# Layer 1 attention: weigh the rows of x3 first, multiply by the folded value matrix afterwards

**Trace summary.** The page is one execution under the profiler, slowest core; times in us unless marked ns, Lnnn a source line. Parts: engine busy times, 40 slices in busy tenths (PEclk is TensorE's granted clock), DMA queues, the critical chain, the costliest instruction groups (busy, mean ns, idle before and its releaser), DMA issues.

```text
span 430.7 us, 7702 instructions; the slowest of 8 cores (426.7 to 430.7 us)
## 1 busy us (share of the span) xinstructions
PE 403.5 (94%) x2833; PEld 295.1 (69%) x2840; DVE 304.3 (71%) x795; ACT 246.1 (57%) x596; POOL 102.1 (24%) x165
## 2 busy tenths in 40 slices
PE   5899999999999999998889889999999989998984
PEld 2775666666666656655567779788898877875752
DVE  2487769867687888867863355798898896684444
ACT  3324756575856756675673353765775773744540
POOL 1332101011010200005600243425525532303013
PEclk9999999999999999999998999999999998989998
DMA  7941000051000000509100201000000212000000
GB/s 203 318 135 49 2 2 2 1 86 27 2 0 2 2 0 2 137 12 326 41 3 10 90 1 26 11 16 0 2 0 2 62 51 66 2 0 2 0 0 24
DMA packets 7832, 18.48 MB, mean 43 GB/s; under 512 B 1821, under 2 KB 3252, under 8 KB 7156
## 3 DMA queue, kind: packets, MB, share of 16 engines
q1 hardware_dynamic: 7796, 18.00, 14.4%
HBM read 17.73 MB, written 0.26 MB: 42 GB/s over the span
## 4 chain that ended last, share of the span: by engine, by line
PE 81%; DVE 8%; ACT 4%; POOL 2%; DMA 2%; issue 2%; SPq 0%; POOLq 0%; DVEq 0%
PE a_ps_s L741 16%; PE a_ps_o L830 15%; PE a_ps_s L808 12%; PE t_ps_c L1405 7%; PE t_ps_w L1383 6%; PE t_ps_a L261 5%; ACT a_probs L925 2%; PE t_ps_w L1392 2%; DMA a_xt<-in_xt 2%; PE t_ps_h L1431 2%; PE t_ps_c L1451 1%; PE t_ps_x L1312 1%; DVE a_v_s L997 1%; PE l_ps L2009 1%; PE a_ps_s L327 1%
## 5 line engine op out<-in xcount | busy, mean ns | idle before, releaser
L925 ACT ACTIVATE a_probs<-a_probs,a_negmax 128x1024 f32<-128x1024 f32 (+7 forms) x128 | 97.9, 765 | 63.1 <-DVE a_negmax L983 62.3
L983 DVE CUSTOM_DVE_ANT_0 a_probs<-a_ps_s,a_hide 128x1024 f32<-128x1024 f32 (+7 forms) x128 | 88.7, 753 | 10.8 <-PE a_ps_s L808 10.6
L830 PE MATMUL a_ps_o<-a_probs,a_v_s 128*32 128x512 f32 (+3 forms) x768 | 72.5, 501 | 2.9 <-DVE a_v_s L997 2.9
L808 PE MATMUL a_ps_s<-a_qs,a_ks 64*128 64x512 f32 (+3 forms) x576 | 59.4, 351 | 1.0 <-DVE a_negmax L983 0.5
L808 PEld LDWEIGHTS a_ps_s<-a_qs,a_ks 64*128 64x128 f32 x576 | 46.4, 185 | 19.5 <-issue 14.6
L830 PEld LDWEIGHTS a_ps_o<-a_probs,a_v_s 128*32 128x32 f32 x768 | 20.7, 111 | 35.1 <-issue 28.1
L741 PE MATMUL a_ps_s<-a_x_hi,a_w_hi 128*128 128x512 f32 (+1 forms) x66 | 28.9, 438 | 4.4 <-DVE a_x_lo L604 4.4
L1549 ACT ACTIVATE t_pr<-t_ps_w,t_mx 128x78 f32<-128x78 f32 x128 | 28.7, 370 | 6.2 <-DVE t_mx L1673 6.1
L1405 PE MATMUL t_ps_c<-k_vw,t_pt 128*128 128x256 f32 (+1 forms) x140 | 31.4, 379 | 0.0
L261 PE MATMUL t_ps_a<-k_wc,t_heads 128*128 128x256 f32 x128 | 30.0, 381 | 0.0
L1405 PEld LDWEIGHTS t_ps_c<-k_vw,t_pt 128*128 128x128 f32 (+1 forms) x140 | 26.6, 190 | 4.5 <-issue 0.5
(11 more groups left out here) (235 smaller groups left out, 787.7 us busy)
## 6 DMA issues: line engine op xcount, KB each, us to landing
x_wkv<-in_wkv SPq DMA_DIRECT2D x3, 768.0 KB, 5.5
a_w<-in_a_w SPq DMA_DIRECT2D x8, 256.0 KB, 8.7
x_wkv<-in_w_t SPq DMA_DIRECT2D x2, 1024.0 KB, 12.9
a_wv<-in_a_wv SPq DMA_DIRECT2D x4, 256.0 KB, 9.6
x_wq_t<-in_wq_t SPq DMA_DIRECT2D x1, 1024.0 KB, 4.8
x_wout<-in_wout SPq DMA_DIRECT2D x1, 1024.0 KB, 7.7
k_wc<-in_wc SPq DMA_DIRECT2D x1, 1024.0 KB, 10.5
t_xb<-in_x SPq DMA_DIRECT2D x4, 256.0 KB, 3.3
```

Of the source, the lines that this page charges most:

```text
L808: mm = pe.matmul(ps_s[:, h, at:at + hi - lo], ks[rows, m % 2, a, keys], qs[m % 2][rows, b, lo:hi], start=(a, b) == (0, 0), stop=a == 1)
L830: mm = pe.matmul(ps_o[rows, lo:hi], v_s[:, i % 2, k, rows], probs[:, i % 2, c // 2, at:at + hi - lo], start=j == 0, stop=last)
L925: nc.scalar.activation(probs[:, i % 2, h, lo:lo + n], probs[:, i % 2, h, lo:lo + n], ACT.Exp, bias=negmax[:, m % 2, j, h:h + 1], scale=-1. ...
L983: nc.vector.tensor_tensor_reduce(probs[:, i % 2, h, lo:lo + n], ps_s[:, h, lo:lo + n], hide[:, 0:n], -DH ** -0.5, 3.4e38, ALU.add, ALU.min ...
```

**Old kernel.**

| what | us |
|---|---|
| time, median of 3 runs (lowest and highest) | 433.64 (432.39 to 488.02) |
| time of the profiled execution | 432.64 |
| its span on the slowest core | 430.7 |
| TensorE matmul busy | 403.5 (94% of the span) |
| TensorE weight load busy | 295.1 (69%) |
| VectorE busy | 304.3 (71%) |
| ScalarE busy | 246.1 (57%) |
| GpSimd busy | 102.1 (24%) |

**Reference program.**

```python
q = (y_all @ Wq + bq) / jnp.sqrt(jnp.asarray(dk, y_all.dtype))
k = y_all @ Wk + bk
v = y_all @ Wv + bv
scores = jnp.einsum('bid,bjd->bij', q, k)
causal = jnp.tril(jnp.ones((T, T), dtype=bool))
scores = jnp.where(causal, scores, -jnp.inf)
weights = jax.nn.softmax(scores, axis=-1)
ctx = jnp.einsum('bij,bjd->bid', weights, v)
return ctx @ Wo + bo
...
x = _layernorm(x + _L1_attn_ref(x, ...), axis=-1)
```

**Patch.**

`x3` is kept for all tiles in `keep.x3`, in place of the values `vw1v`. The per-tile `values` and their copies are dropped. After `turn_keys`, `weigh_rows` multiplies each tile's x3 (stationary, 128 x 128) by the transposed exponentials (128 moving columns), for both halves of the features, so the weighted rows come out transposed; ScalarE copies them to `c_t`, and `weigh_values` is two matmuls with `wvo`. In `token_stage_1` the next slot's `turn_probs` stands between the two. VectorE no longer waits for a buffer before it writes x3, and `score_keys` has a wait of its own for `x3t_out`. Pool's memset of the ones moves from turn 1 to turn 2. The wait of `turn_x2` for `vw_out` becomes one for `x3t_out`.

```diff
-        x3 = early.sb("t0_x3", [P, 2, D + 4])
...
-        def values_of(pe, n):
-            pe.wait_ge(x3t_out, n + 1)
-            for e in range(DC):
-                mm = pe.matmul(values_at(n), keep.x3t[:, e, n * P:(n + 1) * P], keep.wvo[:, e, :], start=e == 0, stop=e == DC - 1)
-            mm.then_inc(vw, 1)
-
-        def values_taken(act, n):
-            act.wait_ge(vw, n + 1)
-            nc.scalar.copy(keep.vw1v[:, n, :], values_at(n)).then_inc(vw_out, 1)
...
                 elif n >= 2:
-                    pe.wait_ge(vw_out, n - 1)
+                    pe.wait_ge(x3t_out, n - 1)
...
-                at(values, FORWARD)
...
             last(hidden, NT - 1)
+            layer_1.tensor.weigh_rows(pe, 0)
+            folding.tensor(pe, 2, 4)
             layer_1.tensor.weigh_values(pe, 0)
-            folding.tensor(pe, 2, 4)
...
-            last(values, NT - 3)
...
-                at(values_out, FORWARD)
...
             last(hidden_values, NT - 1)
+            layer_1.scalar.rows_weighed(act, 0)
             folding.scalar(act, 2, 4)
...
-            last(values_out, NT - 3)
...
-                if n >= 2:
-                    dve.wait_ge(own.picked, n - 1)
-                    dve.wait_ge(x3t, n - 1)
-                norm_apply(X3N, n, t, r3[:, t % 2, :], x3[:, t % 2, 4:D + 4])
+                norm_apply(X3N, n, t, r3[:, t % 2, :], keep.x3[:, n, 4:D + 4])
...
+        c_t = rooms["wc"].sb("l_c_t", [P, SLOTS, DC, P])
...
                 pe.wait_ge(sem["q_out"], s + 1)
+                pe.wait_ge(tail.x3t_out, KEYS[s] // P)
...
+            def weigh_rows(pe, s):
+
+                for e in range(DC):
+                    for i, (lo, hi) in enumerate(spans(KEYS[s])):
+                        if e == 0:
+                            pe.wait_ge(sem["pt_a_out"], spans_before(s) + i + 1)
+                        for k in range(lo, hi, P):
+                            mm = pe.matmul(ps_q[s][:, e * P:(e + 1) * P], keep.x3[:, k // P, 3 + e * P:3 + (e + 1) * P],
+                                           pt_a[s][:, k:k + P], start=k == 0, stop=k + P == KEYS[s])
+                mm.then_inc(sem["c_a"], 1)
+
+            @staticmethod
             def weigh_values(pe, s):
 
-                for i, (lo, hi) in enumerate(spans(KEYS[s])):
-                    pe.wait_ge(sem["pt_a_out"], spans_before(s) + i + 1)
-                    for k in range(lo, hi, P):
-                        mm = pe.matmul(ps_o[s], pt_a[s][:, k:k + P], keep.vw1v[:, k // P, :], start=k == 0, stop=k + P == KEYS[s])
+                pe.wait_ge(sem["c_out"], s + 1)
+                for e in range(DC):
+                    mm = pe.matmul(ps_o[s], c_t[:, s, e, :], keep.wvo[:, e, :], start=e == 0, stop=e == DC - 1)
                 mm.then_inc(sem["o_a"], 1)
...
+            def rows_weighed(act, s):
+                act.wait_ge(sem["c_a"], s + 1)
+                nc.scalar.copy(c_t[:, s].rearrange("p e n -> p (e n)"), ps_q[s]).then_inc(sem["c_out"], 1)
...
         step.project(pe, 1)
-        tail.values_of(pe, NT - 2)
         step.score_keys(pe, 1)
-        tail.values_of(pe, NT - 1)
         step.score(pe, 0)
         fold.taken(pe, fold.N - 3)
-        pe.wait_ge(tail.vw_out, NT)
         step.turn_keys(pe, 1)
+        step.weigh_rows(pe, 1)
+        step.turn_probs(pe, 0)
         step.weigh_values(pe, 1)
-        step.turn_probs(pe, 0)
...
-        tail.values_taken(act, NT - 2)
         step.load_exponential()
-        tail.values_taken(act, NT - 1)
         step.exponential_keys(act, 1)
         step.turned_keys(act, 1)
         step.exponentials(act, 0)
+        step.rows_weighed(act, 1)
         step.turned_probs(act, 0)
...
-            keep.vw1v = t.sb("k_vw1v", [P, NT, D])
+            keep.x3 = t.sb("k_x3", [P, NT, D + 4])
```

More of the change, by code:

```diff
@@ L1240, in token_stage_0 @@
         hs = early.sb("t0_hs", [P, 5, G])
-        x3_place = early.at
-        x3 = early.sb("t0_x3", [P, 2, D + 4])
         x2 = late.sb("t0_x2", [P, G, D])
@@ L1265, in token_stage_0 @@
         tail.own, tail.fold = own, folding
+        tail.x3t_out = x3t_out = t_.sem("t0_x3t_out")
         layer_1 = tail.steps = Layer1(nc, t_, keep, out, tail)
@@ L1296, in token_stage_0, with turned_at @@
         x3t = t_.sem("t0_x3t")
-        x3t_out = t_.sem("t0_x3t_out")
-        vw, vw_out = t_.sem("t0_vw"), t_.sem("t0_vw_out")
         first = start.N_VW
-        def values_at(n):
+        def turned_at(n):
             return ps_x[:, 0:D] if n < NT - 1 else ps_h[:, 1, 0:D]
@@ L1461, in turn_x3 @@
                 if n == NT - 2:
-                    pe.wait_ge(vw_out, n)
+                    pe.wait_ge(x3t_out, n)
                 for e in range(DC):
-                    mm = pe.transpose(values_at(n)[:, e * P:(e + 1) * P], x3[:, t % 2, 3 + e * P:3 + (e + 1) * P], ident[:])
+                    mm = pe.transpose(turned_at(n)[:, e * P:(e + 1) * P], keep.x3[:, n, 3 + e * P:3 + (e + 1) * P], ident[:])
                 mm.then_inc(x3t, 1)
-            def values(n, t):
-                values_of(pe, n)
             def turn(at, u):
@@ L1560, in turned_x3 @@
                 act.wait_ge(x3t, n + 1)
-                nc.scalar.copy(keep.x3t[:, :, n * P:(n + 1) * P], values_at(n).rearrange("p (e n) -> p e n", e=DC)).then_inc(x3t_out, 1)
+                nc.scalar.copy(keep.x3t[:, :, n * P:(n + 1) * P], turned_at(n).rearrange("p (e n) -> p e n", e=DC)).then_inc(x3t_out, 1)
             def turned_probs(n, t):
@@ L1575, in turned_probs @@
                     ins.then_inc(pt_out, 1)
-            def values_out(n, t):
-                values_taken(act, n)
             def turned_hidden(n, t):
@@ L1752, in x3_of @@
             def x3_of(n, t):
-                if n >= 2:
-                    dve.wait_ge(own.picked, n - 1)
-                    dve.wait_ge(x3t, n - 1)
-                norm_apply(X3N, n, t, r3[:, t % 2, :], x3[:, t % 2, 4:D + 4])
+                norm_apply(X3N, n, t, r3[:, t % 2, :], keep.x3[:, n, 4:D + 4])
             def pick(n, t):
                 dve.wait_ge(normed[X3N], n + 1)
-                own.pick(nc, dve, n, x3[:, t % 2, 4:D + 4])
+                own.pick(nc, dve, n, keep.x3[:, n, 4:D + 4])
             def turn(at, u):
@@ L1857, in turn @@
                     folding.clear_operands()
-                if u == 1:
-                    pool.wait_ge(start.weighed[0], start.weighed[1])
-                    nc.gpsimd.memset(x3[:, :, 3:4], 1.0).then_inc(ones, 1)
                 if u == 2:
                     start.taken(pool, start.N - 1)
+                    nc.gpsimd.memset(keep.x3[:, :, 3:4], 1.0).then_inc(ones, 1)
                     nc.gpsimd.memset(own.rows[:, :, 3:4], 1.0).then_inc(own.ones, 1)
@@ L1882, in _ @@
             layer_1.pool.add_row_attention(pool, 0)
-        tail.values_of, tail.values_taken = values_of, values_taken
-        tail.res3, tail.vw_out, tail.hqt_out = res3, vw_out, hqt_out
+        tail.res3, tail.hqt_out = res3, hqt_out
     return tail
@@ L1941, in __init__ @@
         ps_f = [bank(2, 0, D), bank(0, 0, D)]
-        names = ("own_t", "own_out", "proj", "q_out", "scores_a", "max_a", "exp_a", "rsum_a", "turned_a", "pt_a_out", "o_a",
+        names = ("own_t", "own_out", "proj", "q_out", "scores_a", "max_a", "exp_a", "rsum_a", "turned_a", "pt_a_out", "c_a", "c_out", "o_a",
                  "x4t", "x4t_out", "xb4", "xb5", "scores", "max", "exp", "sum", "rsum", "prn", "turned", "pt_out", "o",
```

**After the run.** The edit cost 0.73% of the run time.

The changed kernel took 436.60 us (median of 4 runs, 436.23 to 436.85), the kernel before 434.09 us beside it. The ratio is 1.0073, 95% interval 1.0051 to 1.0095: slower by about 3.2 us (0.0073 x 434), where 432.1 us was forecast. Some medians of the kernel before hold a slow run (488.02 us here) and the ratios are taken from fast runs alone, so a ratio is not quite the quotient of the medians beside it.

What follows compares the result with a forecast made beforehand. TensorE was taken to set the pace in layer 0's turns, busy 19.95 of 20 us. The terms -3.7 - 0.9 - 0.45 + 2.3 + 1.2 gave -1.5 us, so 432.1 us, range 428.5 to 435 us.

Steps and rivals of the forecast that it cites:

- the turns of layer 0: Layer 0's turns: five tiles' values products leave TensorE, 0.86 us each, 4.3 in all; 3.7 us counted, VectorE being close behind.
- the drain: After the turns: the sixth tile's product saves 0.9 us, while slot 0's weighing of rows costs 1.2 us more.
- slot 1's attention: Slot 1's serial chain: 32 passes (3.5 to 4.6 us), copy (0.5), two wvo matmuls (0.86, 0.2 to drain); plus 2.3 us.
- sentence on the other side: Turns run into VectorE's small-step chain and gain nearly nothing, tail pays fully, idle stretches lower the clock: about 436 us.
- slot 0's attention: Slot 0, 2.70 us for 8 passes before: copy hides behind the folding, the two wvo matmuls do not; plus 1.2 us.
- The seventh and eighth products: Last two tiles' values products, mostly filling waits: 0.35 us back beside the queries' copy, 0.1 beside mask and exponential.

**Why the prediction was wrong.**

The forecast was 1.5 us faster (432.1 us, range 428.5 to 435); measured was a ratio of 1.0073, about 3.2 us slower (436.6 us). Four stretches are named below: the turns of layer 0 (up to the folding of the second layer's weights), the drain (from there to the turn of slot 1's own rows), own rows to mask (slot 1's projection and scores) and mask to residual (slot 1's attention).

**The main cause of the slowdown is TensorE's clock, which no term of the sum held.** In the second layer's slot 1 stage, in the projection and the scores, the granted clock fell from 1.00 to 0.50 (of 2.4 GHz) for 3.4 us on all eight cores, and for 6.8 us on three. On the slowest core the projection took 2.05 us and the scores 5.89 us, against 1.16 and 3.71 at full clock: 3.1 us. With unused matmuls in TensorE's waits around this stage, and nothing else altered, the clock stayed at 1.00 there on all cores, and the changed kernel took 432.91 us beside 432.95 for the kernel before (ratio 1.0008, 0.9991 to 1.0026). By these ratios about 2.8 of the 3.2 us (0.0065 x 434; with both intervals 1.6 to 4.0) are the falls. By the slowest cores of the two profiles it is 2.0 of 3.2 us, because the kernel before has a fall in the drain on that core that the changed one hasn't. What TensorE did before the falls: it waited 1.10 us for ScalarE's copy of the hidden values, 6 us ahead of the stage, where the kernel before kept it full, and then 1.33 us for VectorE's last norm as before. The Trainium skill, "TensorE: Matmul & The Clock Gate", section "What's actually happening", says that the array's clock comes through a gate set by how busy the engine has been, and that activity releases it. By that rule, the trace agrees: the levels seen there are 0.50 and 1.00, and with the waits filled the clock stayed at 1.00.

The prediction named such idle stretches at a lower clock only in its sentence on the other side, and gave them no term. That sentence (the turns give back nearly nothing, the tail pays in full, about 436 us) is close to what was measured. The trace of the kernel before had a price for a fall: around 380 us the eight passes that weigh slot 0's values took 2.70 us on a core with a fall and 1.73 on one without.

**The turns of layer 0: minus 3.7 us forecast, minus 1.1 measured.** This is the step of the sum that was most mis-sized. The five products of 0.86 us did leave TensorE, but a full turn shrank from 16.00 to 15.63 to 15.72 us only, since VectorE's order then holds it; the first of the five stretches gave 0.75 us, the last nothing, and 0.6 us were lost again before the folding. With those products put back as unused work the turn took 15.99 us again. The timeline of the changed kernel, TensorE of core 3, shows the wait that appeared in each turn:

```profile
315.34 0.61 PE L1428 MATMUL t_ps_h<-k_ident_b,t_hq 128*128 128x128 bf16 x8
316.13 0.69 PE L1370 MATMUL t_ps_w<-k_wk,t_nt 128*128 128x468 f32 x2 [0.18 <-DVE t_nt_lo L1645]
```

VectorE of the same core waits in that turn for nothing but GpSimd, three times, and TensorE's next turn of hidden values starts right behind the last line here, at 330.97 us:

```profile
316.68 0.49 DVE L1678 SCALAR_TENSOR_TENSOR t_r<-t_cn,t_rstd,t_x 128x256 f32<-128x256 f32 x1 [0.22 <-POOL t_rstd L1808]
...
326.11 0.41 DVE L1617 TENSOR_SCALAR k_x<-t_r,t_mv,t_rstd 128x256 f32<-128x256 f32 x1 [0.37 <-POOL t_rstd L1808]
326.96 0.27 DVE L1629 TENSOR_SCALAR t_mv<-t_mv,t_rstd 128x1 f32<-128x1 f32 x1 [0.44 <-POOL t_rstd L1808]
...
330.22 0.69 DVE L1723 TENSOR_SCALAR t_hq<-t_hid 128x1024 bf16<-128x1024 f32 x1
```

In the kernel before, VectorE still waited for TensorE in the same turn:

```profile
318.74 0.56 DVE L1673 TENSOR_REDUCE t_mx<-t_ps_w 128x5 f32<-128x390 f32 x1 [0.38 <-PE t_ps_w L1383]
```

From busy times of 19.95 us (TensorE) and 17.28 us (VectorE) in 20 the prediction took VectorE to be "close behind" and still counted 3.7 of 4.3 us, for which it gave no working. VectorE's part of a turn is a row of dependent small operations and waits for GpSimd, and it was out of room 0.3 to 0.4 us below TensorE's period.

**The drain: plus 0.3 forecast (product minus 0.9, slot 0's attention plus 1.2), plus 0.84 measured.** The dropped product gave nothing: TensorE now waits 1.10 us at that place for ScalarE's copy of the hidden values. With that product cut to almost nothing in the kernel before, the drain stayed at 18.27 us. Slot 0's extra work was 1.78 + 0.86 us against 1.73 at full clock, so plus 0.9; the mechanism was right and the size a little high.

**The seventh and eighth products: minus 0.45 forecast, minus 0.14 measured.** From the own rows to the mask the stage took 6.37 us with them and 6.23 without, at full clock. That they fill waits was right; but the copy that they hid is now waited for, and the scores, which stand alone between two waits, show 3.71 instead of 3.43 us.

**Slot 1's attention: plus 2.3 forecast, plus 1.58 measured** (mask to residual 7.84 to 9.42 us). The mechanism was right: 32 passes of 128 columns, one turn of probabilities that covers the copy, and two more matmuls, all on the chain. They took 3.84, 0.55 and 1.06 us, that is 0.12 us a pass. The forecast sum was wrong here, not its terms: 404.83 us, 3.5 to 4.6 for the passes, 0.5 for the copy, 0.86 and 0.2 for the two matmuls end at 409.9 to 411.0 us, and not at 410.9 to 411.3. That is plus 1.2 to 2.3 us, and with the measured 3.84 it is plus 1.6.

Without any fall the terms sum to -1.1 + 0.84 - 0.14 + 1.58 = +1.2 us: even at full clock the change gives nothing, and the forecast of a gain rested on the turns. Of the 4.7 us between the forecast (1.5 faster) and the measured 3.2 slower, 2.7 us are therefore sizes in the sum, nearly all of it the turns (2.6), and the remaining 2.0 the falls. The 1.2 us are seen between cores with the same falls: with TensorE's waits filled in both kernels, from layer 0's first turn of hidden values to the end, 147.7 against 146.5 us; and in the spans averaged over all cores and ten runs each, 429.2 against 427.9 us. In the kernel's time, which is the slowest core's, they don't show: there the two kernels with filled waits took 432.91 and 433.09 us, apart by less than their intervals.

**What stays open.** Why a fall comes on all cores of the changed kernel isn't settled. Dropping the late products alone from the kernel before left it at two cores of eight in this stage. Putting them back into the changed kernel left it at seven of eight, though no longer double, with the same waits of TensorE in the 8 us before the stage (1.33 and 0.17 us) as in the kernel before, where three and six cores fell. So the idle time there does not by itself explain how many cores fall; the distance from an earlier fall may count as well. In two profiles of the kernel before none of the five cores that fell in the drain fell again in the stage; in the changed kernel, whose drain is 0.84 us longer, all four did, and with the late products put back two of three. No run changed that distance alone, and which of the waits counts for how much was not tried one by one.

**What to carry to other kernels.**

Where TensorE sets the pace, ask what becomes of its clock when work is taken from it: price a fall from a stretch of the same kernel at 0.50, look for waits ahead of a serial stage, and test the suspicion by filling the waits with unused matmuls, which costs one edit. Work that leaves a busy engine is worth only what the next engine's order leaves free, and that is read from its waits in one period rather than from busy shares. Trading work per tile for work behind a softmax moves it from where it overlaps to where everything waits for it.

**What the runs showed of the hardware.**

- In slot 1's stage the clock fell to half with no single wait of TensorE longer than 1.33 us in the 8 us before: both in the changed kernel and in three and six cores of the kernel before. A fall cost 1.4 to 1.7 us of a TensorE-bound stretch, a double one 2.9 to 3.1.
- Cores that run the same program differ in which falls they have, and one kernel's count varies from profile to profile (three and six cores). The time of the slowest core hides part of that.
- Some cores ran at a granted clock of 0.81, for 30 us in one run, always two or more of one die together. The Trainium skill, "TensorE: Matmul & The Clock Gate", section "Seeing it yourself", names a peak-current limiter at 13/16 of the clock for a whole die. The value agrees (13/16 = 0.8125), the whole die does not always: here it held on two cores of the four, or four of four, and was absent in five of eight profiles.
